# Flamingo block on one core: highs and lows of the attention rows split by tokens instead of features, four fill products instead of ten

## What was changed

High and low parts are made for the first 256 tokens (both feature halves), then for the last 256; before, they were made for all tokens of the first 128 features, then of the last. ScalarE waits for the two `normalise` steps that it needs and no longer for all four. TensorE waits ahead of each half of `out_proj` for that half's low part, and no longer ahead of the first for both. `output_hi` and `output_lo` are still issued twice a batch, in the same places of each engine's program. Ahead of the last `out_proj` stand four fill products instead of ten.

```diff
             def out_proj(b, dsts):
 
-                pe.wait_ge(aT_ready, 2 * b + 2)
                 for n, dst in enumerate(dsts):
+                    pe.wait_ge(aT_ready, 2 * b + 1 + n)
                     for t in (2 * n, 2 * n + 1):
...
             pe.wait_ge(at_ready, T * NB)
-            keep_busy(10)
+            keep_busy(4)
             out_proj(NB - 1, (bank[2], bank[3]))
...
-            def output_hi(b, c):
-
-                act.wait_ge(at_ready, T * b + T)
-                act.activation(aT2[0][:, c, :], at[:, c, :], ACT.Copy).then_inc(aT_hi, 1)
+            def output_hi(b, n):
+
+                act.wait_ge(at_ready, T * b + 2 * n + 2)
+                half = slice(2 * n * P, 2 * n * P + 2 * P)
+                act.activation(aT2[0][:, :, half], at[:, :, half], ACT.Copy).then_inc(aT_hi, 1)
...
             def output_lo(b):
-                for c in range(KD):
-                    dve.wait_ge(aT_hi, 2 * b + c + 1)
-                    low(aT2[1][:, c, :], at[:, c, :], aT2[0][:, c, :], aT_ready)
+                for n in range(2):
+                    dve.wait_ge(aT_hi, 2 * b + n + 1)
+                    half = slice(2 * n * P, 2 * n * P + 2 * P)
+                    low(aT2[1][:, :, half], at[:, :, half], aT2[0][:, :, half], aT_ready)
```

## The computation

```python
def block(x, ctx, g_xattn, g_ffn, ...):
    q, k, v = layernorm(x) @ Wq + bq, ctx @ Wk + bk, ctx @ Wv + bv     # 16 heads of 16
    qf, kf = relu(q @ Wf + bf), relu(k @ Wf + bf)                      # 64 features a head
    kv = einsum('bshf,bshd->bhfd', kf, v)
    att = einsum('bshf,bhfd->bshd', qf, kv) / (qf . sum(kf) + 1e-8)
    x = x + tanh(g_xattn) * (att.reshape(B, S, 256) @ Wo + bo)
    # feed-forward on layernorm(x): SwiGLU, layernorm, down; 512 gathered tokens also
    # go through the best of 8 experts, and their rows are replaced
    x = x + tanh(g_ffn) * ffn(layernorm(x), index, ...)
    return x
```

## Where the time went without the edit

| | |
|---|---|
| time, median of 3 | 197.41 us |
| the profiled execution's own time | 199.38 us |
| its span | 197.5 us, mean granted clock 0.987 |
| PE busy | 178.9 us (91%) |
| DVE, ACT, POOL busy | 133.2, 104.3, 117.6 us |
| chain that ended last, by engine | PE 55%, DVE 20%, ACT 6%, POOL 6%, DMA 5%, issue 5% |
| L774 ScalarE high parts of the attention rows | x8, 623 ns each, 15.0 us idle before, for L1144 |
| L1144 VectorE `at` | x16, 415 ns each |
| L368 first product of `out_proj` | x32, 294 ns each, 1.6 us idle before, for the lows at L1012 |
| idle of PE before L445 at 105.78 | 1.22 us, for nothing that the profile shows |

### One profiled run, no edit

The page is one execution under the profiler, slowest core; times in us unless marked ns, Lnnn a source line. Parts: engine busy times, 40 slices in busy tenths (PEclk is TensorE's granted clock), DMA queues, the critical chain, the costliest instruction groups (busy, mean ns, idle before and its releaser), DMA issues.

```text
span 197.5 us, 5228 instructions
## 1 busy us (share of the span) xinstructions
PE 178.9 (91%) x2052; PEld 137.3 (70%) x2052; DVE 133.2 (67%) x354; ACT 104.3 (53%) x207; POOL 117.6 (60%) x152
## 2 busy tenths in 40 slices
PE   7879899989999999999997889989799999999870
PEld 5677565869577885778865678979577568676550
DVE  5777688398653956538565589597684667988860
ACT  4437696183762657626574456774864755222200
POOL 1021888998899658990049197777320227666771
PEclk9999999999999999999999999999969999999998
DMA  6999520073008500090110003023200303011011
GB/s 166 291 361 361 189 106 3 0 251 126 3 2 276 201 0 0 0 265 0 66 42 3 3 0 106 27 74 115 84 24 0 109 0 108 0 53 56 0 63 45
DMA packets 12113, 17.68 MB, mean 90 GB/s; under 512 B 1192, under 2 KB 9512, under 8 KB 12096
## 3 DMA queue, kind: packets, MB, share of 16 engines
q1 hardware_dynamic: 11200, 15.77, 24.4%
q0 software_dynamic: 608, 1.58, 2.6%
q10 hardware_dynamic: 288, 0.12, 0.2%
HBM read 11.17 MB, written 4.72 MB: 80 GB/s over the span
## 4 chain that ended last, share of the span: by engine, by line
PE 55%; DVE 20%; ACT 6%; POOL 6%; DMA 5%; issue 5%; SPq 1%; DVEq 0%; POOLq 0%; ACTq 0%
PE bank L368 11%; PE bank L370 10%; PE bank L369 9%; DVE at L1328 4%; PE bank L425 4%; PE bank L445 4%; PE bank L450 3%; DMA xs<-in_x 3%; PE bank L434 3%; PE bank L382 2%; PE bank L417 2%; DVE ctx_lo L1012 2%; DVE xnT_lo L1012 2%; DMA qf<-scratch_x,gidx 2%; DVE at L1144 1%
## 5 line engine op out<-in xcount | busy, mean ns | idle before, releaser
L785 ACT ACTIVATE kf<-bank 128x512 f32<-128x512 f32 x24 | 12.6, 601 | 9.2 <-PE bank L417 9.2
L791 ACT ACTIVATE qf<-bank,cols_sb 128x512 f32<-128x512 f32 x24 | 14.7, 687 | 5.0 <-PE bank L425 5.0
L1445 POOL TENSOR_TENSOR ews_lo<-ew_st,ews_hi 128x512 fp32r<-128x512 f32 x12 | 15.1, 1284 | 1.3 <-ACT ews_hi L802 0.8
L1328 DVE SCALAR_TENSOR_TENSOR at<-bank,oh,at 128x256 f32<-128x256 f32 x28 | 13.5, 484 | 2.6 <-PE bank L370 1.1
L1431 POOL TENSOR_SCALAR xn<-xs,nm_cur,rs_cur 128x256 f32<-128x256 f32 x8 | 5.3, 677 | 15.4 <-PE bank L382 15.4
L368 PE MATMUL bank<-ews_hi,kT_hi 128*128 128x512 f32 x32 | 13.9, 433 | 0.2 <-DVE kT_lo L1012 0.2
L370 PE MATMUL bank<-ews_lo,kT_hi 128*128 128x512 f32 x32 | 13.1, 410 | 0.0
L369 PE MATMUL bank<-ews_hi,kT_lo 128*128 128x512 f32 x32 | 13.1, 410 | 0.0
L774 ACT ACTIVATE ctx_hi<-at 128x512 fp32r<-128x512 f32 x8 | 4.6, 623 | 15.0 <-DVE at L1144 15.0
L1519 POOL TENSOR_TENSOR ctx_lo<-kTf,ctx_hi 128x512 fp32r<-128x512 f32 x4 | 5.2, 1294 | 11.2 <-ACT ctx_hi L896 11.1
L368 PE MATMUL bank<-wo_hi,ctx_hi 128*128 128x256 f32 x32 | 9.4, 294 | 1.6 <-DVE ctx_lo L1012 1.6
(11 more groups left out here) (243 smaller groups left out, 610.2 us busy)
## 6 DMA issues: line engine op xcount, KB each, us to landing
ew_st<-in_ew SPq DMA_DIRECT2D x4, 768.0 KB, 4.7
scratch_x<-xs SPq DMA_DIRECT2D x4, 512.0 KB, 4.2
out<-kf SPq DMA_DIRECT2D x4, 512.0 KB, 3.0
ctx_sb<-in_ctx_t SPq DMA_DIRECT2D x3, 512.0 KB, 6.5
xs<-in_x SPq DMA_DIRECT2D x1, 1536.0 KB, 12.2
x_cur<-xs SPq DMA_DIRECT2D x3, 512.0 KB, 6.8
ctx_sb<-in_ctx_t SPq DMA_DIRECT2D x2, 256.0 KB, 4.7
xs<-in_x SPq DMA_DIRECT2D x1, 512.0 KB, 6.7
```

Of the source, the lines that this page charges most:

```text
L785: act.activation(kf_flat[:, j * 512:j * 512 + 512], bank[2 + g][:], ACT.Relu).then_inc(kf_act, 1)
L791: act.activation(qf[:, j, :], bank[2 + g][:], ACT.Relu, bias=col(C_BF)).then_inc(qf_act, 1)
L1328: last = dve.scalar_tensor_tensor(acc, halves(bank[j])[:, r, :], oh[:, t, u:u + 1], addend, ALU.mult, ALU.add)
L1445: pool.tensor_tensor(ew2[1][:, b * ECB + n, :], ew_st[:, n, :], ew2[0][:, b * ECB + n, :].bitcast(F32), ALU.subtract).then_inc(ew_lo, 1)
```

## A guess before measuring

TensorE, busy for 91% of the span, was taken to wait for VectorE where the change acts. First pass 0.45 plus tail 0.15 made 0.6 us, 197.4 to 196.8 us, range 196.0 to 197.5.

## On the chip

New time over old: 0.9943, so faster.

| | kernel before | changed kernel |
|---|---|---|
| median of 20 executions of each | 198.10 us | 197.44 us |
| ratio | | 0.9943, 95% interval 0.9918 to 0.9967 |
| time of the profiled execution, its span | 199.38 us, 197.5 us | 197.73 us, 195.9 us |

What follows compares the result with a forecast made beforehand.

Steps and rivals of the forecast that it cites:

- The first pass, predicted 0.45 us: Attention loop's first pass: TensorE's 0.83 us idle before the output product goes, but only about 0.45 us is kept.
- the cap: First pass: unmoved VectorE index arithmetic, residuals to 47.57 and ReLUs to 48.86 instead of 49.29 limit gain to about 0.45 us.
- The second and third pass, predicted nothing: Attention loop's later two passes: TensorE never waits for the low parts there, so no gain.
- The tail, predicted 0.15 us: Behind the loop: output product 1.3 us earlier, but GpSimd's low parts still end at 119.01, leaving 0.1 to 0.2 us.
- The fills, predicted to cost nothing either way: Tail, before the last output product: ten fills start it at 114.7, not near 114.1; the other six cost nothing.
- The clock, predicted to hold: Tail: TensorE idles about 0.9 us before 119; a halved clock for 3.3 us of products, 200.1 us, was called unlikely.
- faster by over 0.5%: Outcome for the whole kernel's time, given chance 0.27; within 0.5% had 0.67 and slower 0.06.

## Review

### Why the prediction had the direction right and the gain too small

**The main cause.** TensorE stood idle for 0.83 us in the first pass of the attention loop, waiting for the second low part of the attention rows, and this wait is gone. It had been made by GpSimd: VectorE's subtraction stood behind a GpSimd addition and took 1.69 us instead of 0.69. In what follows "the spread" is the first of the small products at L461, the fixed point from which times are counted in each trace; the tail is the work on the last batch's rows behind the loop. With the split by tokens in the loop alone, the stretch from the first pass's spread to the tail's went from 73.34 to 72.47 us, which is 0.87 us and the same as with the whole change, and the kernel measured 0.9948 (0.9910 to 0.9986) of the time before. The whole change measured 0.9943 (0.9918 to 0.9967), or 1.1 us; 0.87 + 0.22 us of the tail is 1.09.

**The first pass, predicted 0.45 us, measured 0.87.** That the 0.83 us wait was the thing to look at was right, and so was that the first half would be there before TensorE needs it. The step that failed is the cap: that VectorE's index arithmetic, residuals and ReLUs would not move and so hold TensorE back. The low parts were taken as fixed in start and length, and they were not. Counted from the spread, they were over at 5.12 us instead of 5.64. The index arithmetic behind them took 0.19 us longer, so the residuals' start moved by 0.33, from 8.35 to 8.02. The prediction also set the ReLUs end to start behind the residuals, while their rows overlap by 0.09 us (47.98 against 48.07). These 0.33 and 0.09 us are what the cap of 0.45 lacked: the two ReLUs ended at 10.62 instead of 11.48, and TensorE had no wait left in the pass.

**Why they moved.** The low parts are subtractions with both inputs in SBUF, and GpSimd was casting and adding the bias row at that time. Before, VectorE came 0.15 us after GpSimd's addition had begun, and its first subtraction took 1.69 us; the plain one takes 0.69. After, it came 0.03 us before, took 0.68 us, and the addition was held up instead (1.78 for 1.29). With that GpSimd work moved out of the kernel before's first pass, and no split by tokens, the two subtractions took 1.29 us instead of 2.71 and TensorE did not wait. The Trainium skill states such a rule in SBUF — State Buffer, section Who interferes with whom: a VectorE instruction with two SBUF inputs contends with a GpSimd instruction that reads SBUF, and the issue order decides which of them waits. The traces agree, with 1.69 and 0.68 us for the same subtraction either side of that order.

**What each part of the split is worth.** With the change in place but TensorE again waiting for both low parts, 0.54 of the 0.87 us remained. So more than half of the gain is that ScalarE starts on half of the tokens, VectorE's low parts come 0.18 us sooner (2.75 us behind the spread instead of 2.93), ahead of GpSimd's addition at 2.78, and together take 0.34 us less (2.37 for 2.71); the earlier release of TensorE gives 0.33. The prediction gave all of it to the release.

**The second and third pass, predicted nothing:** right. TensorE did not wait for the low parts there before, and from one spread to the next these passes take 24.58 and 23.29 us before, 24.59 and 23.27 after. It was close in the second: its low parts take 2.46 us now instead of 1.71, against other GpSimd work. In the kernel before with GpSimd's work moved they took 2.13 us, and TensorE, which waits for both there, stood idle for 0.27 us.

**The tail, predicted 0.15 us, measured 0.22.** The prediction said that the output product moves by 1.3 us and VectorE's residual by 0.65 to 0.85, but that GpSimd's low parts hold TensorE's next big product, so that only TensorE's lag behind them comes back. That was right: the output product starts 1.18 us earlier behind the spread, the residuals end 0.82 us earlier, and TensorE then idles 0.77 us for GpSimd. The next big product moved by 0.24 us (8.09 to 7.85 behind the spread). The term was undersized for two reasons. The lag was taken to the first weight load, at 119.14, while the product itself starts at 119.24; from there it went from 0.23 to 0.06 us. And GpSimd's low parts, taken as ending at the same time whatever the change does, end 0.07 us sooner (7.79 for 7.86). With the tail's part alone the kernel measured 0.9975 (0.9944 to 1.0007), which can't be told from no change; in the traces the tail is 19.99 to 20.00 us in all four kernels with tokens there, with ten fills as with four, and 20.22 to 20.24 in all four by features.

**The fills, predicted to cost nothing either way:** right for the changed kernel, where ten fills gave the same stretch and tail as four. They delayed the output product by 0.21 us and not by the 0.6 of the prediction, and that ended in the wait for GpSimd. It does not hold without the split, of which the prediction did not speak: the kernel before with four fills measured 1.0042 (1.0006 to 1.0078).

**The clock, predicted to hold:** right. Behind the 0.77 us wait the granted clock stayed at 1.00 up to 123 us, and the mean over the executions was 0.991 with and without the change. The half-clock stretch near 145 us that the two traces differ by, 1.5 us, is in the one before and not in the one after; with the mean clocks equal it is no part of the gain.

**The number.** 196.8 us was counted down from 197.41, the median of three executions. Over 20 executions of each, the kernel before is at 198.10 and the changed one at 197.44, just inside the range of 196.0 to 197.5. The starting point was 0.69 us too low, which the range took up. Against the difference of the medians, 0.66 us, the forecast 0.6 looks exact, and that is luck: by the ratio the gain is 1.1 us and by the traces 1.09, about twice the forecast. The ratio of 0.9943 lies on the side of "faster by over 0.5%", which had been given 0.27, but its interval reaches to both sides of that border.

### What to carry to other kernels

When an engine waits for a VectorE subtraction or addition, compare its length with that of the same instruction elsewhere in the trace: here 1.69 us for one that takes 0.69 meant that it stood behind GpSimd, and then its end was not a fixed time but hung on 0.2 us of issue order. A split that hands over the first half may gain more from starting the chain sooner (0.54 us here) than from the release (0.33). And traces of kernels whose executions spread by 1% are compared between fixed instructions on either side of the change, not by their spans.

### What the runs showed of the hardware that was not expected

A VectorE subtraction with both inputs in SBUF and a GpSimd addition held each other up, the later one for most of what was left of the earlier. When GpSimd had begun 0.15 us earlier and had 1.14 us left, VectorE took 1.69 us for 0.69. When VectorE had begun 0.03 us earlier and had 0.65 us left, GpSimd took 1.78 for 1.29. It repeated: 1.69, 1.69 and 1.74 us on VectorE in the three traces with the old order and this GpSimd work in place, 1.74 to 1.78 on GpSimd in the four with the new one.

Six fill products fewer ahead of a wait that stayed (1.38 us of idle TensorE instead of 0.72) went with a lower granted clock over 12 executions, 0.983 on average against 0.990 of the kernel before on that chip, and 0.4% more time; with the wait shortened to 0.20 us in the changed kernel, or to 0.80 us with the release undone, the same four fills went with 0.991 and 0.990. That the fills caused it is not shown.
